# Reciprocal and plain square roots of five norms per batch: Newton chains on VectorE or a power instruction on GpSimd

**Profile.** How to read it: one execution, slowest core, us unless ns; L and a number is a source line. 1 busy time by engine, 2 the same in 40 slices (tenths; PEclk the granted TensorE clock), 3 DMA queues, 4 the chain that set the end, 5 groups by cost and what they waited for, 6 DMA issues and landing times.

```text
span 379.1 us, 5543 instructions; the slowest of 8 cores (374.3 to 379.1 us)
## 1 busy us (share of the span) xinstructions
PE 321.5 (85%) x1964; PEld 258.8 (68%) x1964; DVE 264.8 (70%) x881; ACT 185.2 (49%) x385; POOL 62.7 (17%) x85
## 2 busy tenths in 40 slices
PE   2903999788769699989999999898998998989994
PEld 2902787665438555567988998687896455578994
DVE  2898333788898976677873497899999825576332
ACT  0301445343724665573527364848567567337441
POOL 9573000000532500301200000006141000000000
PEclk9965799899956899989999999999999999699998
DMA  6960000000000000000000000000000000000001
GB/s 149 318 217 2 0 0 3 0 0 3 0 0 0 0 3 0 3 0 2 2 2 0 2 0 3 20 2 1 0 3 3 18 0 3 0 2 0 2 1 40
DMA packets 3331, 7.57 MB, mean 20 GB/s; under 512 B 428, under 2 KB 2408, under 8 KB 3048
## 3 DMA queue, kind: packets, MB, share of 16 engines
q1 hardware_dynamic: 3304, 7.23, 6.5%
HBM read 6.48 MB, written 0.75 MB: 19 GB/s over the span
## 4 chain that ended last, share of the span: by engine, by line
PE 53%; DVE 32%; ACT 7%; issue 3%; DMA 2%; SPq 1%; DVEq 0%; ACTq 0%
PE P L717 5%; PE PC L968 5%; PE P L842 5%; PE P L865 5%; DVE KZ L1335 4%; DVE MX L1351 4%; PE P L881 4%; PE P L656 3%; PE P L968 3%; PE P L658 3%; PE P L657 3%; DVE HC L1440 3%; DMA WS<-in_split_w 2%; PE P L727 2%; ACT ET L1087 2%
## 5 line engine op out<-in xcount | busy, mean ns | idle before, releaser
L1351 DVE TENSOR_REDUCE MX<-P 124x1 f32<-124x367 f32 x96 | 44.6, 530 | 4.0 <-PE P L842 3.9
L1087 ACT ACTIVATE ET<-P 124x372 f32<-124x372 f32 (+1 forms) x96 | 40.4, 495 | 11.1 <-PE P L881 9.9
L1116 ACT ACTIVATE G<-PC,C 128x372 f32<-128x372 f32 x48 | 27.0, 574 | 30.1 <-PE PC L658 29.8
L968 PE MATMUL PC<-W,G 128*124 128x128 f32 x288 | 37.4, 274 | 0.9 <-ACT G L1116 0.9
L842 PE MATMUL P<-KZ,Q 128*124 128x372 f32 x96 | 34.0, 421 | 3.9 <-DVE V L1342 3.5
L968 PEld LDWEIGHTS PC<-W,G 128*124 128x124 f32 x288 | 35.4, 186 | 1.9 <-ACT G L1116 1.2
L881 PE MATMUL P<-Q,KZ 128*124 128x372 f32 (+1 forms) x96 | 32.8, 391 | 2.2 <-ACT ET L1087 1.9
L583 POOL TENSOR_TENSOR GATE<-GATE 128x1 f32<-128x1 f32 x19 | 4.7, 245 | 176.6 <-ACT QKF L1068 170.8
L1067 ACT ACTIVATE QKR<-P,C 128x372 fp32r<-128x372 f32 x32 | 18.6, 581 | 19.4 <-PE P L658 13.8
L842 PEld LDWEIGHTS P<-KZ,Q 128*124 128x124 f32 x96 | 19.3, 209 | 12.0 <-DVE MX L1351 6.3
L881 PEld LDWEIGHTS P<-Q,KZ 128*124 128x124 f32 (+1 forms) x96 | 16.5, 184 | 13.7 <-ACT ET L1087 10.2
(11 more groups left out here) (218 smaller groups left out, 761.2 us busy)
## 6 DMA issues: line engine op xcount, KB each, us to landing
WS<-in_split_w SPq DMA_DIRECT2D x1, 1536.0 KB, 15.5
W<-in_weights SPq DMA_DIRECT2D x1, 1280.0 KB, 18.8
W<-in_weights SPq DMA_DIRECT2D x1, 896.0 KB, 10.9
XX<-in_x SPq DMA_DIRECT2D x8, 95.5 KB, 6.3
FW<-in_ffw SPq DMA_DIRECT2D x1, 514.5 KB, 12.3
WS<-in_split_w SPq DMA_DIRECT2D x1, 512.0 KB, 8.6
out<-HC SPq DMA_DIRECT2D x4, 124.0 KB
W<-in_weights SPq DMA_DIRECT2D x1, 448.0 KB, 5.6
```

The lines of the kernel that those rows point to most:

```text
L968: mm = pe.matmul(tm((e + 1) % 2, k.PC)[:, c, :], chunk(k.G1[:, (2 * e + j) % 4, :], c), w("w2", 2 * e + j), start=(j == 0), stop=(j == 1))
L1087: s.activation(l.ET[0:rows, h % ET_HEADS, k, :], l.P[0:rows, st_bank(i), 0:NT], ACT.Exp, scale=FACTOR).then_inc(l.exp1.sem, 1)
L1116: s.activation(k.G1[:, t % 4, :], k.PC[:, bank, 0:NT], ACT.Gelu, bias=col("b1", t))\
L1351: v.tensor_reduce(l.MX[:, u // CH, u % CH:u % CH + 1], l.P[0:TP, (1 + u) % 3, 0:L], AX.X, ALU.max)\
```

**Old kernel.**

- median of 3: 381.75 us
- profiled execution, span: 379.1 us
- PE busy: 321.5 us (85%)
- DVE busy: 264.8 us (70%), 881 instructions
- ACT busy: 185.2 us (49%)
- POOL busy: 62.7 us (17%), 85 instructions
- chain that ended last: PE 53%, DVE 32%, ACT 7%, issue 3%

**Computes.**

```python
def layernorm(x, eps=1e-05):
    m = jnp.mean(x, -1, keepdims=True); v = jnp.var(x, -1, keepdims=True)
    return (x - m) / jnp.sqrt(v + eps)
# tok: convolution of 9 taps, scaled by the norm of its window
wnorm = jnp.sqrt(jnp.maximum(window_sum_of_squares(x), 0.0))
scale = jnp.where(wnorm < 1.0, 1.0, 1.0 / (wnorm + 1e-7))
h = relu(tanh-of-norm(conv(x) * scale) + bias)      # (32, 367, 128)
h = h + attention0(layernorm(h))     # MLPs of 512 to embeddings, keys, queries; softmax
h = h + ffn0(layernorm(h))           # ffn0 begins with a layernorm of its input; 512 hidden, gelu
h = h + attention1(layernorm(h))     # 8 heads of 16
h = h + ffn1(layernorm(h))           # top 2 of 8 experts, 256 hidden, all experts computed
```

**Patch.** Each chain of twelve VectorE operations is replaced by one GpSimd `tensor_tensor` with `ALU.pow`, against a constant tile of 0.5 or -0.5. VectorE signals that the input is written and waits for a semaphore before it uses the result. For the window norm the product of x and its reciprocal root on VectorE goes as well, since the power is 0.5 there. The steps are put into GpSimd's order, the split of fc1 comes after the first two powers of batch 0 and the first of batch 1, and VectorE's order loses the Newton steps. A semaphore of one step (`hm_ready`) is joined with `hn_ready`.

```diff
+ROOT_IN, RSTD1_IN, RSTD2_IN = 1, 8, 15
+RSTDB_IN = (3, 7)
...
     "gpsimd": """
-        b0.presets a0.window b1.presets a1.window a0.split_fc1 c0.split_w1 b0.split_qk b0.qk0 b0.qk1 b0.qk2
-        b0.qk3 b1.qk0 b1.qk1 b1.qk2 b1.qk3 a2.window a3.window b2.qk0 b2.qk1 b2.qk2 b2.qk3 b3.qk0 b3.qk1
-        b3.qk2 b3.qk3
+        b0.presets a0.window b1.presets a0.root a1.window a0.rstd1 a1.root a0.split_fc1 c0.split_w1 a1.rstd1
+        b0.split_qk a0.rstd2 a1.rstd2 b0.rstd1 b1.rstd1 b0.qk0 b0.qk1 b0.qk2 b0.qk3 b1.qk0 b1.qk1 b1.qk2
+        b1.qk3 b0.rstd2 a2.window a2.root a2.rstd1 b1.rstd2 a3.window a3.root a3.rstd1 a2.rstd2 a3.rstd2
+        b2.rstd1 b3.rstd1 b2.qk0 b2.qk1 b2.qk2 b2.qk3 b3.qk0 b3.qk1 b3.qk2 b3.qk3 b2.rstd2 b3.rstd2
     """.split(),
...
     "vector": """
-        a0.squares a0.window a0.root a0.root.0 a0.root.1 a0.root.2 a0.clamp a0.split_hid a0.norm1 a1.window
-        a0.rstd1 a1.root a0.rstd1.0 a1.root.0 a0.rstd1.1 a1.root.1 a0.rstd1.2 a1.root.2 a0.scale1 a1.clamp
-        a0.turn1 a1.norm1 a1.rstd1 a1.rstd1.0 a1.rstd1.1 a1.rstd1.2 a1.scale1 a0.queries a0.keys a0.emb
+        a0.squares a0.window a0.clamp a0.split_hid a0.norm1 a1.window
+        a0.scale1 a1.clamp
+        a0.turn1 a1.norm1 a1.scale1 a0.queries a0.keys a0.emb
         a0.scores a1.turn1 a0.scores/1 a0.scores/2 a1.queries a0.probsT a0.recip a0.attend a0.moments2 a1.keys
...
+            l.power = sig("power", 5)
...
-            l.dveA = sig("dveA", 50)
+            l.dveA = sig("dveA", 16)
...
-            l.dveB = sig("dveB", 29)
+            l.dveB = sig("dveB", 7)
...
+                for at, step, of, into, x in ((ROOT_IN, "a.root", l.smA[:, 1, :], l.smA[:, 0, :], 0),
+                                              (RSTD1_IN, "a.rstd1", l.smA[:, 1, :], l.smA[:, 0, :], 1),
+                                              (RSTD2_IN, "a.rstd2", pair(l.smA, 1), pair(l.smA, 10), 1)):
+
+                    yield step
+                    g.wait_ge(l.dveA.sem, l.dveA.at(n, at))
+                    g.tensor_tensor(into, of, POWER[0:TP, x, 0:of.shape[1]], ALU.pow).then_inc(l.power.sem, 1)
+                    if b == 0 and step == "a.rstd1":
+
+                        yield "a.split_fc1"
+                        split_fc1()
+
+            def split_fc1():
+
+                g.wait_ge(ffw_loaded.sem, 16)
+                gate(8)
+                g.tensor_scalar(F1H[:, :], FW[:, 0:H0], 1.0, 0.0, ALU.mult, ALU.add).then_inc(f1_split.sem, 1)
+                g.wait_ge(f1_split.sem, 1)
+                g.tensor_tensor(F1L[:, :], FW[:, 0:H0], F1H[:, :], ALU.subtract).then_inc(f1_split.sem, 1)
...
+            def power_b(l, n, turn):
+
+                yield f"b.rstd{turn}"
+                g.wait_ge(l.dveB.sem, l.dveB.at(n, RSTDB_IN[turn - 1]))
+                g.tensor_tensor(l.smB[:, 0, :], l.smB[:, 1, :], POWER[0:TP, 1, 0:CH], ALU.pow).then_inc(l.power.sem, 1)
...
+                yield from power_b(l, n, 1)
...
+                yield from power_b(l, n, 2)
 
             g.memset(GATE[:, :], 0.0)
-            g.memset(MAGIC[:, :], 0x5F3759DF)
+            g.memset(POWER[:, 0, :], 0.5)
+            g.memset(POWER[:, 1, :], -0.5)
...
-            def rsqrt(y, x, small, at, link, step):
-
-                yield step
-                link.wait()
-                n = x.shape[1]
-                scratch = small[:, at:at + 4, :].rearrange("p a c -> p (a c)")
-                half, t = scratch[:, 0:n], scratch[:, n:2 * n]
-                v.tensor_scalar(half, x, -0.5, None, ALU.mult)
-                link(v.tensor_scalar(t.bitcast(I32), x.bitcast(I32), 1, None, ALU.logical_shift_right))
-                link.mark(v.tensor_tensor(y.bitcast(I32), MAGIC[0:TP, 0:n], t.bitcast(I32), ALU.subtract))
-                for k in range(3):
-                    yield f"{step}.{k}"
-                    link.wait()
-                    link(v.tensor_tensor(t, y, y, ALU.mult))
-                    link(v.tensor_tensor(t, t, half, ALU.mult))
-                    link.mark(v.scalar_tensor_tensor(out=y, in0=t, scalar=1.5, in1=y, op0=ALU.add, op1=ALU.mult))
-
...
-                yield from rsqrt(l.smA[:, 0, :], l.smA[:, 1, :], l.smA, 2, link, "a.root")
+                link.at(ROOT_IN)
 
                 yield "a.clamp"
-                link.wait()
-                link(v.tensor_tensor(l.smA[:, 0, :], l.smA[:, 0, :], l.smA[:, 1, :], ALU.mult))
+                v.wait_ge(l.power.sem, l.power.at(n, 1))
...
-                yield from rsqrt(l.smA[:, 0, :], l.smA[:, 1, :], l.smA, 2, link, "a.rstd1")
+                link.at(RSTD1_IN)
 
                 yield "a.scale1"
-                link.wait()
+                v.wait_ge(l.power.sem, l.power.at(n, 2))
...
-                yield from rsqrt(pair(l.smA, 10), pair(l.smA, 1), l.smA, 16, link, "a.rstd2")
+                link.at(RSTD2_IN)
 
                 yield "a.scale2"
-                link.wait()
+                v.wait_ge(l.power.sem, l.power.at(n, 3))
...
-                    yield from rsqrt(l.smB[:, 0, :], l.smB[:, 1, :], l.smB, 2, link, f"b.rstd{turn}")
+                    link.at(RSTDB_IN[turn - 1])
                     yield f"b.scale{turn}"
-                    link.wait()
+                    v.wait_ge(l.power.sem, l.power.at(n, 3 + turn))
                     for c in range(CH):
```

More of the change, by code:

```diff
@@ L171 @@
     "vector": """
-        a0.squares a0.window a0.root a0.root.0 a0.root.1 a0.root.2 a0.clamp a0.split_hid a0.norm1 a1.window
-        a0.rstd1 a1.root a0.rstd1.0 a1.root.0 a0.rstd1.1 a1.root.1 a0.rstd1.2 a1.root.2 a0.scale1 a1.clamp
-        a0.turn1 a1.norm1 a1.rstd1 a1.rstd1.0 a1.rstd1.1 a1.rstd1.2 a1.scale1 a0.queries a0.keys a0.emb
+        a0.squares a0.window a0.clamp a0.split_hid a0.norm1 a1.window
+        a0.scale1 a1.clamp
+        a0.turn1 a1.norm1 a1.scale1 a0.queries a0.keys a0.emb
         a0.scores a1.turn1 a0.scores/1 a0.scores/2 a1.queries a0.probsT a0.recip a0.attend a0.moments2 a1.keys
[L176 to L180, removed]
+        a1.emb a1.scores a1.scores/1 a1.scores/2 a0.scale2 a0.scale3
+        a1.probsT a1.recip a0.attn a1.attend a1.moments2 a1.scale2
+        a1.scale3 a0.fc2 a0.last a1.attn a0.result b0.norm1 b0.scale1 a1.fc2 b0.bias a1.last b0.turn1 a1.result b1.norm1 b0.qk0 b0.qk1 b1.scale1 b0.qk2 b1.bias b0.qk3 b0.values b0.s0 b0.s0/1 b0.s1 b0.s1/1 b0.s2 b0.s2/1
         b0.s3 b0.s3/1 b0.s4 b0.s4/1 b0.s5 b1.turn1 b0.s5/1 b0.s6 b0.s6/1 b0.s7 b0.s7/1 b0.s8 b0.s8/1 b0.s9
@@ L184 @@
         b1.s5/1 b1.s6 b1.s6/1 b1.s7 b1.s7/1 b1.s8 b1.s8/1 b1.s9 b1.s9/1 b1.s10 b1.s10/1 b1.s11 b1.s11/1
[L185 to L190, removed]
-        a3.keys a2.probsT a2.recip a3.emb a3.scores a3.scores/1 a3.scores/2 a2.attend a2.moments2 c0.e3
[L192 to L196, removed]
+        b1.maxT b1.maxT/0 b1.maxT/1 b1.maxT/2 b1.maxT/3 b0.ctx b0.proj b0.norm2 b0.scale2 a2.window a2.clamp a2.norm1 c0.router
+        c0.x_low c0.top2 c0.rank c0.combT a2.scale1 b1.ctx c0.bias
+        a2.turn1 b1.proj c0.e0 b1.norm2 b1.scale2 a3.window a3.clamp a3.norm1 a2.queries c0.e1 a2.keys a3.scale1 a2.emb a2.scores a3.turn1 a2.scores/1 c0.e2 a2.scores/2 a3.queries
+        a3.keys a2.probsT a2.recip a3.emb a3.scores a3.scores/1 a3.scores/2 a2.attend a2.moments2 c0.e3
+        a3.probsT a3.recip a2.scale2 c0.e4 a2.scale3 a3.attend
+        a3.moments2 c0.e5 a2.attn c0.e6 a3.scale2 a3.scale3 a2.fc2
+        c0.e7 a2.last a3.attn c1.router c1.x_low a2.result b2.norm1 c1.top2 c1.rank c1.combT b2.scale1 a3.fc2 b2.bias c1.bias a3.last b2.turn1 a3.result c1.e0
+        b3.norm1 b2.qk0 c1.e1 b2.qk1 b3.scale1 b2.qk2 c1.e2 b2.qk3
         b2.values b2.s0 b2.s0/1 c1.e3 b2.s1 b2.s1/1 b2.s2 b3.bias b3.turn1 c1.e4 b2.s2/1 b2.s3 b2.s3/1 b2.s4
@@ L201 @@
         b3.s6 b3.s6/1 b3.s7 b3.s7/1 b3.s8 b3.s8/1 b3.s9 b3.s9/1 b3.s10 b3.s10/1 b3.s11 b3.s11/1 b3.maxT
-        b3.maxT/0 b3.maxT/1 b3.maxT/2 b3.maxT/3 b2.ctx b2.proj b2.norm2 b2.rstd2 b2.rstd2.0 b2.rstd2.1
-        b2.rstd2.2 b2.scale2 c2.router c2.x_low c2.top2 c2.rank c2.combT b3.ctx c2.bias b3.proj c2.e0 b3.norm2
-        b3.rstd2 b3.rstd2.0 c2.e1 b3.rstd2.1 b3.rstd2.2 b3.scale2 c2.e2 c3.router c3.x_low c2.e3 c3.top2
+        b3.maxT/0 b3.maxT/1 b3.maxT/2 b3.maxT/3 b2.ctx b2.proj b2.norm2 b2.scale2 c2.router c2.x_low c2.top2 c2.rank c2.combT b3.ctx c2.bias b3.proj c2.e0 b3.norm2
+        c2.e1 b3.scale2 c2.e2 c3.router c3.x_low c2.e3 c3.top2
         c3.rank c3.combT c2.e4 c3.bias c3.e0 c3.e1 c2.e5 c3.e2 c3.e3 c3.e4 c2.e6 c3.e5 c3.e6 c2.e7 c3.e7
@@ L267, in tower_kernel @@
         GATE = sb("GATE", [128, 16])
-        MAGIC = sb("MAGIC", [128, 6], I32)
+        POWER = sb("POWER", [128, 2, 6])
         def w(name, i=0, width=D):
@@ L332, in ab_lane @@
             l.gelu_n = sig("gelu_n", 1)
-            l.hn_ready = sig("hn_ready", 1)
+            l.hn_ready = sig("hn_ready", 2)
             l.presets = sig("presets", 2)
-            l.dveB = sig("dveB", 29)
+            l.dveB = sig("dveB", 7)
             l.n3_ready = sig("n3_ready", 2)
@@ L359, in ab_lane @@
```

(28 more changed lines are left out.)

**After the run.** New time over old: 0.959, so faster.

The kernel after takes 366.04 us (median; 365.71 to 366.29), the kernel before 381.35 us beside it: 15.3 us less, a ratio of 0.959 with a 95% interval of 0.9564 to 0.9616. Some executions of a kernel run slower, with a lower granted clock on the cores of one die; the ratios leave them out, and a median in the experiments that includes one is raised by at most 0.3 us. The profiled execution spans 364.5 us where it spanned 379.1 us.

The account below looks back on a forecast made before the run. Bounds: PE idle 14.47 us at the start while splits stretch DVE's Newton steps, and later layer norms serial on DVE. 381.75 - 10 (start) - 8.5 (later roots) gives 363 us; 355 to 372 us in 8 of 10 cases.

Parts of the forecast that it names:

- the norm comes 12 us earlier: At the start: the first NA (normalised input of the first attention) is there near 21.5 us instead of 33.5 us.
- the term of 10 us: At the start: 10 us of the 12 count, since the splits then stall DVE's next operations.
- its root is one GpSimd instruction and stands ahead of the splits: At the start: after statistics end at 20.33 us, one POOL instruction and three scalings give NA near 21.5 us.
- a power costs about 0.245 us, each site returns 1.8 us: Layer norms: a power costs POOL's smallest tensor-tensor, 0.245 us, plus some 0.2 us for two handovers; each site returns 1.8 us.
- Nine such sites: After the start: some nine chains lie on the chain of waits and return 16 us together, about half reaching the end.
- the later roots bring 8 to 9 us at the end: After the start: about half of 16 us reaches the end, as PE is nearly full or other batches' work stands behind.
- the slow case: Whole kernel: dear powers, splits held back and queue waits of Q work undo the start's gain, near 387 us; slower: 0.05.
- The second term of 8.5 us: After the start: the figure taken off for the later roots, from 8 to 9 us reaching the end.
- the way to slower: POOL's powers: at 3.6 us each, nine sites would lose 1.6 us apiece, ending near 387 us; slower: 0.05.

**Why the prediction was right, and where its terms were off.**

The main cause of the measured 15.3 us is the start. With powers in only the four roots of the start, and GpSimd's splits of weights into high and low parts behind them, the kernel took 369.3 us, 12.3 us under 381.6 us; with powers in only the other 16 roots it took 377.8 us, 3.8 us under. In the trace before, a three-element VectorE operation lasted 4.48 us while a GpSimd split of 4.49 us ran, and others of the same stretch 1.77, 1.03 and 2.20 us. They are Newton steps of batch 0's first layer norm and, the longest, of batch 1's window root, which is woven between them. PE stood idle for 14.47 us until batch 0's norm was there; after the change the norm reached PE at 21.6 us instead of 33.6 us. Whether it would have been enough to move batch 1's window root behind batch 0's norm was not tried.

- *Predicted: at the start the norm comes 12 us earlier, of which 10 us count.* Right in mechanism and in the 12.0 us. The four powers alone gave 12.3 us, but between 9.9 and 15.0 us (their executions took 366.6 to 371.6 us), so the term of 10 us is not shown to be too small. The reason given for taking off 2 us, that the splits stall the next operations, did happen (one operation of 4.67 us), but to batch 1, while PE had the hidden layers of batch 0 to run.
- *Predicted: the norm comes early because its root is one GpSimd instruction and stands ahead of the splits.* Both count, and the order alone gives only a part. With all roots as Newton chains and the splits held until the first reciprocal root was done, the kernel gained 4.1 us. With the splits held until XLa of batch 0 was written (the low part of the transposed norm, the last input of the first hidden matmul) it gained 7.3 us. In the first of the two a 4.49 us split caught an operation of batch 1 that stands ahead of XLa, and the first hidden matmul started at 31.37 us though the norm had been there since 24.3 us. The remaining 5.0 us to 12.3 us go with the power instructions. By the traces about 2 us of them are the shorter root: from the end of the statistics to the first hidden matmul 4.6 us, where the chains without any split beside them took 6.7 us. About 2 us more come later, as the powers leave fewer VectorE operations to be held: with the longer hold, operations of batch 1's chain lasted 4.52 and 2.22 us. What makes up the last 1 us stays open.
- *Predicted: a power costs about 0.245 us, each site returns 1.8 us.* This term was mis-sized. A power of three values took 0.85 to 0.87 us and one of six 1.32 us. From the statistics to the scaling an undisturbed root takes 0.97 us where the chain took 2.27 us, so a site returns 1.3 us and not 1.8 us. Nine such sites would be 11.7 us and half of that 5.9 us, not 8 to 9.
- *Predicted: the later roots bring 8 to 9 us at the end.* They brought 3.8 us. Beside the price of a power, the step that failed is that it took the wait of other GpSimd work behind a power for a danger of the slow case only. The window sums of batches 2 and 3 wait behind a power whose input comes after their own: those of batch 2 began 2.2 us after theirs was written, where it was 0.14 us before. PE idled 1.47 us for them, and on seven of eight cores its granted clock then fell to the lower level, which cost 1.64 us more. With these steps exchanged the whole kernel went from 366.04 to 362.37 us, and the kernel with 16 powers from 377.8 to 374.65 us. Without that wait the 16 powers are worth 7.1 us.
- *Predicted: 363 us, from 10 plus 8.5 us.* The measured 366.04 us lies in the range of 355 to 372 us, with the parts at about 12.3 and 3.8 us. The second term of 8.5 us lies well outside what the 16 powers alone gave, 3.0 to 4.7 us. That the sum missed by only 3 us is in part luck, since the first part came out 2.3 us above its term, within its own width.
- *Predicted as the way to slower: powers of 3.6 us each.* It did not come about: the dearest power took 1.33 us.

The Trainium skill (SBUF — State Buffer, "Who interferes with whom") says that a VectorE instruction with two SBUF inputs contends with a GpSimd instruction that reads SBUF, that one in a 2-port mode contends with GpSimd too, and that the shared port pair is an exclusive lock. The trace agrees beside the splits: 4.48 us beside a split of 4.49 us, ending with it, and 4.67 us beside 4.81 us. Four operations of the Newton chains beside the splits lasted 1.77, 4.48, 1.03 and 2.20 us in the kernel before, where one takes 0.16 us. It does not agree beside a power: the three scalings of NA that took 3.79 us beside splits kept their 0.86 us there, so for the power the measurement decides.

The Trainium skill (TensorE: Matmul & The Clock Gate, "Part 1: The HAM clock gate") says that PE's clock has two levels, set by how busy PE has been of late. The trace of the slowest core agrees: a granted clock of 0.52 from 146 to 149 us, after a stretch with 1.53 us of work in 3 us, and 1.00 at the same step when the window sums came first. Core 0 idled as long (1.48 us) and kept 1.00, so the idle time alone does not say when the clock falls.

**What to carry to other kernels.**

Before counting what a chain of small VectorE operations costs by its instructions, look for operations that last many times their usual time and ask which GpSimd instruction ends with them; here the four roots of that stretch were worth 12.3 us and the 16 others 3.8 us. Look at what else is woven into the chain, too: the longest hold here was on another batch's root. When work is taken out from beside such instructions, follow VectorE's order to the next thing the matrix engine waits for: the stall moves to the next operation, and it is gained only once that one is through too. And when a wait is put into an in-order engine, compare when its input comes with when the inputs of the steps behind it come; exchanging two pairs of steps gave 3.7 us.

**What was not expected of the hardware.**

- The price of a GpSimd power hardly looks like a fixed cost alone: 0.85 to 0.87 us for 3 values a partition and 1.32 us for 6, so about 0.15 us for each further value by these two points, beside a mean of 0.245 us for a one-value addition in the kernel before.
- The three scalings of NA ran beside a power at their usual length (0.86 us, from 20.7 us on), and the same three of the next batch took 3.79 us beside splits (from 33.0 us on). So this power did not hold VectorE as a split does. Operations on three values a partition were held for 4.14 and 4.52 us: smallness does not protect. Which property of the GpSimd instruction decides was not tried.
